# A small GpSimd operation ahead of every gather in layers 1 to 3 of a graph network

### What does this kernel compute?

```python
h = jnp.maximum(_layernorm(x, axis=-1), 0.0)
x = x + _L0_gnn_ref(h, ...)              # edge MLP times gathered rows, segment sum
...
# layer 1 (4 heads) and, in its form with 8 heads and self scores, layer 3
e = leaky_relu(es[src] + ed[dst], SLOPE)
m = jax.ops.segment_max(e, dst, num_segments=N)
ex = jnp.exp(e - m[dst])
alpha = ex / segment_sum(ex, dst)[dst]
out = jax.ops.segment_sum(alpha[:, :, None] * z[src], dst, num_segments=N)
...
# layer 2
h = x @ w_nbr
msgs = adj_vals[:, None] * h[edge_src]
agg = jax.ops.segment_sum(msgs, edge_dst, num_segments=x.shape[0])
return agg + x @ w_own + bias
```

### What was edited?

One `gate` operation runs ahead of every gather. Before, layers 1 and 3 had one ahead of the first and one ahead of the third gather of each four, and layer 2 had one ahead of the first. The gate tile grows so that each operation writes an element of its own, and the counts that ScalarE waits for follow the new number of operations.

```diff
@@ gather_indices (layer 2, ScalarE)
-                        act.wait_ge(s_gt, (k + ahead - u + 8) // 4)
+                        act.wait_ge(s_gt, k + ahead - u + 6)
@@ gather_rows (layer 2, GpSimd)
                 if j % 4 == 0:
-
-
                     pool.wait_ge(s_ib, (k - j) // 4 + j // 4 + 1)
-                    h = j // 4
-                    pool.tensor_tensor(gate[0:1, h:h + 1], gate[0:1, 4:5], gate[0:1, 4:5], ALU.mult).then_inc(s_gt, 1)
+                pool.tensor_tensor(gate[0:1, j:j + 1], gate[0:1, u:u + 1], gate[0:1, u:u + 1], ALU.mult).then_inc(s_gt, 1)
                 pool.indirect_dma_start(G[j][:, :], None, rows,
                                         bass.IndirectOffsetOnAxis(ap=ib[:, j:j + 1], axis=0)).then_inc(s_g[j], 16)
@@ edge_attention (layers 1 and 3)
-                ib, gate = se.sb("ib", [P, 2 * C], I32), se.sb("gate", [1, 6 * C4])
+                ib, gate = se.sb("ib", [P, 2 * C], I32), se.sb("gate", [1, 10 * C4])
@@ its GpSimd part
                                 for j in range(4 * q, 4 * q + 4):
-                                    if j % 4 == 2:
-                                        v = 4 * C4 + w
+                                    if j % 4:
+                                        v = 4 * C4 + 3 * w + j % 4 - 1
                                         pool.tensor_tensor(gate[0:1, v:v + 1], gate[0:1, 3 * C4:3 * C4 + 1], gate[0:1, 3 * C4:3 * C4 + 1], ALU.mult).then_inc(s_i, 1)
                                     pool.indirect_dma_start(G[:, par * C + j, 0:ROW], None, tab,
@@ its ScalarE part
-                                act.wait_ge(s_i, 2 * C4 * a_ + 1)
+                                act.wait_ge(s_i, 4 * C4 * a_ + 1)
@@ edge_sum
-                ib, gate = se.sb("ib", [P, u], I32), se.sb("gate", [1, 5])
+                ib, gate = se.sb("ib", [P, u], I32), se.sb("gate", [1, u + 1])
```

### What did one profiled run look like?

One profiled execution on the slowest core, in us unless ns is written; L12 is line 12 of the kernel. 1 busy time (PEld: TensorE's weight loads), 2 busy tenths in 40 slices (PEclk: granted clock), 3 DMA queues, 4 the chain that ended last, 5 costly groups with the idle time before them and its releaser, 6 DMA issues. The chain is left out here.

```text
span 6278.1 us, 81515 instructions
## 1 busy us (share of the span) xinstructions
PE 5021.0 (80%) x19641; PEld 3250.2 (52%) x19641; DVE 4724.9 (75%) x11231; ACT 2086.6 (33%) x5870; POOL 3858.6 (61%) x5285
## 2 busy tenths in 40 slices
PE   2999999999977778877668777777967777777586
PEld 1644444444466666666443343343455555555385
DVE  5699999999855777777755555555768888888766
ACT  2588888888732111111120000000211111111243
POOL 3455555555416888888567777776288777775001
PEclk9999999999987888788786767766968888888898
DMA  6532222222244444444233333334144433332201
GB/s 191 179 91 85 85 85 85 85 85 85 69 143 116 111 111 111 112 111 112 80 103 104 104 103 103 103 103 133 42 123 113 111 107 108 107 108 70 86 10 42
DMA packets 339124, 630.18 MB, mean 100 GB/s; under 512 B 95897, under 2 KB 208973, under 8 KB 338275
## 3 DMA queue, kind: packets, MB, share of 16 engines
q0 software_dynamic: 171200, 474.81, 26.9%
q1 hardware_dynamic: 153884, 137.48, 7.1%
q10 hardware_dynamic: 13616, 13.11, 0.6%
HBM read 553.77 MB, written 67.57 MB: 99 GB/s over the span
## 5 line engine op out<-in xcount | busy, mean ns | idle before, releaser
L290 POOL DMA_INDIRECT G<-table,ib x1760 | 1710.8, 972 | 410.5 <-issue 408.0
L554 PE MATMUL pM<-G,one 128*128 128x260 f32 (+1 forms) x3520 | 1182.5, 435 | 169.6 <-DVE G L413 147.4
L1339 POOL DMA_INDIRECT G<-table,srcI x880 | 831.7, 945 | 611.2 <-ACT zt L1363 574.7
L662 PE MATMUL pM<-G,one 128*128 128x256 f32 x1760 | 813.0, 569 | 249.4 <-issue 148.9
L193 POOL DMA_INDIRECT G<-table,ib x880 | 841.7, 956 | 235.0 <-issue 234.9
L424 DVE TENSOR_TENSOR acc<-acc,pM 128x260 f32 (+1 forms) x1760 | 755.5, 429 | 254.6 <-PE pM L554 182.4
L1466 PE MATMUL pM<-zt,one 128*128 128x512 f32 x1760 | 935.7, 613 | 3.5 <-DVE zt L1412 2.1
L1363 ACT ACTIVATE zt<-G,a4S 128x128 f32<-128x128 f32 x2640 | 856.9, 390 | 0.0
L554 PEld LDWEIGHTS pM<-G,one 128*128 128x128 f32 x3520 | 627.0, 217 | 324.4 <-DVE G L413 237.0
L662 PEld LDWEIGHTS pM<-G,one 128*128 128x128 f32 x1760 | 383.1, 261 | 665.9 <-DVE one L635 457.5
L413 DVE TENSOR_TENSOR G<-G,pX 128x256 f32<-128x256 f32 (+1 forms) x1320 | 655.3, 503 | 43.2 <-issue 43.2
(11 more groups left out here) (311 smaller groups left out, 6903.1 us busy)
## 6 DMA issues: line engine op xcount, KB each, us to landing
G<-table,ib POOLq DMA_INDIRECT x2640, 2.8
far<-step_rec SPq DMA_DIRECT2D x224, 64.0 KB
G<-table,srcI POOLq DMA_INDIRECT x880, 2.7
table<-row SPq DMA_DIRECT2D x100, 128.0 KB, 1.7
acc<-zero SPq DMA_DIRECT2D x21, 512.0 KB, 4.9
table<-row SPq DMA_DIRECT2D x50, 132.0 KB, 1.7
table<-row SPq DMA_DIRECT2D x50, 130.0 KB, 1.9
base<-aux SPq DMA_DIRECT2D x50, 128.0 KB, 1.8
```

What stands on the lines that cost most here:

```text
L290: pool.indirect_dma_start(G[:, par * C + j, 0:ROW], None, tab, bass.IndirectOffsetOnAxis(ap=ib[:, par * C + j:par * C + j + 1], axis=0)).t ...
L554: nc.tensor.matmul(pM[j % R][:, :], one[:, par * C + j, :], G[:, par * C + j, :], start=True, stop=True).then_inc(s_m, 1)
L662: nc.tensor.matmul(pM[j % R][:, :], one[j % R][:, :], G[j][:, :], start=True, stop=True).then_inc(s_m, 1)
L1339: pool.indirect_dma_start(G[:, k % GS, :], None, table[0], bass.IndirectOffsetOnAxis(ap=srcI[:, k:k + 1], axis=0)).then_inc(s_g[k % GS], 16)
```

### How fast was the old version?

| what | value |
|---|---|
| median of 3 runs | 6280.85 us (6276.25 to 6281.03) |
| the profiled execution | 6279.86 us, span 6278.1 us |
| GpSimd (POOL) busy | 3858.6 us, 61% of the span |
| TensorE (PE) busy | 5021.0 us, 80% |
| VectorE (DVE) busy | 4724.9 us, 75% |
| ScalarE (ACT) busy | 2086.6 us, 33% |
| DMA | 630.18 MB, mean 100 GB/s |
| layer 1, 1923 to 3080 us | PE 913.84, DVE 888.63, POOL 935.34 us busy; granted clock 0.79 |
| layer 2, 3240 to 4364 us | PE 878.78, DVE 622.86, POOL 883.27 us busy; granted clock 0.69 |
| layer 3, 4600 to 5750 us | PE 860.44, DVE 981.90, POOL 910.36 us busy; granted clock 0.83 |

### What was expected?

The prediction took GpSimd to set the pace of layers 1 and 2, with some slack in layer 3. Layer 1's 35 us, layer 2's 53 and layer 3's 3 made 91 us, so 6371 us, 8 chances in 10 between 6354 and 6390.

### Did it help?

The kernel now needs 1.6% more time.

The kernel takes 6376.46 us after the change (6373.31 to 6385.63, 8 runs), against 6280.94 us before (8 runs): ratio 1.0155, 95% interval 1.0143 to 1.0166, slower by 95.5 us. The profiled execution took 6382.85 us, its span is 6381.1 us.

What follows compares the result with a forecast made beforehand.

Steps and rivals of the forecast that it cites:

- GpSimd's pace: Layers 1 and 2: GpSimd's gathers set the pace, so added operations there count in full on the path.
- The price of one operation: Between gather ends: 1.25 us without the operation, 1.33 with it, so 0.08 us each, not its own 0.18.
- the 53 us forecast: Layer 2: 660 added operations at 0.08 us each, 53 us, in full on the path.
- layer 1, 440 x 0.08 = 35 us: Layer 1: 440 added operations at 0.08 us each, 35 us, in full on the path.
- Layer 3: slack first: Layer 3: 35 us more GpSimd work against 32.5 us of waiting for TensorE; 3 us taken, 35 at most.
- ScalarE's counts: ScalarE's waits with changed counts stand behind matmuls that come later than the gates, so they cost nothing.
- The rival: Layers 1 and 2 paced by TensorE and VectorE: added cost vanishes, time stays 6281 us; within 0.2% given 0.04.

### Why was the prediction right?

The forecast was 6371 us, slower by 91, from GpSimd's pace; it came out slower by 95.5 us. The mechanism held in all three layers, and one term of the sum was too small. Two slips of the sum are harmless: 6280.85 and 91 make 6372 and not 6371, and the parts given for the 1.33 us between the ends of two gathers (0.01, 0.18, 0.15 and 0.98) add up to 1.32, each being rounded; from end to end it is 1.33.

**The main cause: GpSimd's issuing of gathers is the pace of layers 1 and 2, and each added operation delays the next gather by 0.08 to 0.1 us.** It was said that GpSimd paces layers 1 and 2, since its gathers follow one another without a wait and TensorE ends a few microseconds behind the last one. (In layer 1 it was said that nothing holds the gathers back; they waited for TensorE for 2.1 us in all, which changes nothing.) Shown: with the operation ahead of every gather in layer 2 alone the kernel took 6337.84 us against 6281.2, and in layer 1 alone 6323.99 us. In both, only the layer that was edited grew (54.6 and 40.9 us from first to last gather), and GpSimd's rows account for the whole growth of both layers in the changed kernel (55.6 us of 55.5, and 42.2 of 42.1).

**The price of one operation.** It was taken from the ends of neighbouring gathers, 1.33 us with the operation and 1.25 us without, hence 0.08 us and not the 0.18 us that the operation lasts. Layer 2 measured 55.5 us for 660 operations in the changed kernel, 0.084 each, against the 53 us forecast. The reason for the low price is right too: a plain gather has 0.30 us of idle ahead of it, and a gather behind an operation only 0.15. Seam and operation add 0.20 us and the gap gives back 0.15; the other 0.036 us are the gather itself, which GpSimd takes longer to issue behind an operation (982 ns at the median, 947 without). With two operations ahead of each gather in layer 2, the second cost 0.149 us: the gap and the gather stayed as they were with one. So the first is cheap because it takes the place of a gap, and there is no fixed price per operation.

**The term that was mis-sized: layer 1, 440 x 0.08 = 35 us.** It measured 42.1 us in the changed kernel and 40.9 with layer 1 alone, some 0.095 us per operation. GpSimd's rows in the profiles before and after say where the excess sits: layer 1's gathers grew by 20.7 us in all, 0.047 us for each added operation, where layer 2's grew by 23.7 us for 660 (841.7 to 865.4 us), 0.036 each. The median gather behind an operation takes 982 ns in both layers; the excess is a tail, as 82 of layer 1's 880 gathers took over 1.01 us after the change and 8 of layer 2's, the 82 about three to each of 27 chunks of layer 1. The larger growth of the gathers is about 5 us of the 7; the rest is the rounding of the price, 0.084 taken as 0.08. The price was read in layer 2 and carried over to layer 1, where VectorE is busier (884 against 668 us in the stretches after). Why some gathers stretch there was not tested.

**Layer 3: slack first.** It was said that 35 us of added work would meet 32.5 us of GpSimd's waiting for TensorE, and that about 3 us would be left over. The 3 us were a choice and not worked out, so that they came near is in part luck; what is shown is that the slack is used up first. Layer 3 grew by 2.0 us in the changed kernel, and with the operation in layer 3 alone the kernel took 6284.73 us (ratio 1.0005, 0.9995 to 1.0015), while the 32.5 us of waiting vanished from GpSimd's rows. The same operation that costs 0.084 us in layer 2 costs nothing that can be measured here.

**ScalarE's counts.** It was said that ScalarE's waits for the operations come due before its waits for matmuls and so cost nothing. GpSimd waited 0.3 us for indices in layer 2 before and after, so they cost nothing; the profile after does put two of ScalarE's waits, 11.0 us in all, down to a small operation, against 1114.4 us for matmuls.

**The rival.** The strongest way out was that TensorE and VectorE paced layers 1 and 2 and GpSimd only kept up. The waits could have suggested it: in layer 2 before, TensorE is shown waiting 531.6 us for the selection matrix and 9.4 us for a gather. For layer 2 it fell: 880 operations more on VectorE in layer 2 left the kernel at 6287.35 us (ratio 1.0007, 0.9997 to 1.0016). With two operations per gather on GpSimd the profile shows TensorE waiting 693.6 us for the matrix and 11.1 us for gathers, though only GpSimd had been slowed; the name beside the wait is not what paces it. What stays fixed is the distance: a step's first matmul starts 2.84 us after its gather before, 2.87 us after the change and 2.87 us with two operations (medians of the 880 steps), and a gather's rows land 2.8 us after its start. Nor is it the selection matrices that slowed the layer, though they took longer after the change (403 ns on average against 355): with two operations per gather they took 346 ns while the layer lost 186.7 us. In layer 1 no other engine was slowed by itself; there the evidence is that GpSimd's rows account for the whole loss and that VectorE's waits for gathered rows rose from 53.5 to 91.6 us.

**TensorE's clock** was granted a little lower after (0.66 against 0.69 in layer 2, with matmuls at 591 against 569 ns on average). It set nothing that can be seen here: TensorE follows the gathers at the same 2.84 to 2.87 us in that layer, and the difference is covered by GpSimd's rows alone (gathers +23.7, operations +121.3, idle ahead of gathers -100.5, idle ahead of operations +11.1, together +55.6 of 55.5 us).

That GpSimd's stretch is the limit although the DMA engines are only 0.34 busy there fits the Trainium skill, Perfetto Trace Analysis, section "What "DMA-bound" means": a kernel can be bound on the sequencer of the engine that issues, whose track is then solid with DMA slices, and such a slice is the making of descriptors and not the movement. The trace agrees in part: a gather occupies GpSimd for 0.98 us of every 1.335 and its rows land 2.8 us after its start, while the rest of the pitch is the small operation and gaps. What GpSimd does in the 0.98 us no run here shows.

### What carries over to other kernels?

When an engine issues back to back with no wait in its rows, and its rows hold gaps that repeat ahead of every item, price an added instruction from end to end of neighbouring items with it and without it, not by its own duration: 0.18 us of busy time cost 0.084 us here for the first and 0.149 us for the second. Then ask of each stage whether that engine has waits to give: the same 440 operations cost 42 us in a layer with almost none (2.1 us) and 2 us in one with 32.5 us of them. Judge the pace by who follows whom at a fixed distance, and not by the engine that a wait is put down to.

### What did the runs show of the hardware beyond that?

A gather is itself longer behind a small operation. In layer 2 before the change, the 220 gathers behind one took 982 ns at the median and the 660 others 947. These 0.036 of the 0.084 us would be missed by one who looks only at the gap.

The small operation, 0.18 us as a rule, is now and then about twice as long or more: over 0.36 us in 9 of the 2640 of the changed kernel. One of them stands beside VectorE operations with two inputs in SBUF. VectorE and then GpSimd in layer 3 after:

```profile
5414.83 0.43 DVE L347 TENSOR_TENSOR e<-e,far 128x256 f32<-128x256 f32 x1
5415.29 0.42 DVE L349 SCALAR_TENSOR_TENSOR dK<-dK 128x256 f32<-128x256 f32 x1
```
```profile
5415.34 0.42 POOL L286 TENSOR_TENSOR gate<-gate 1x1 f32<-1x1 f32 x1
5415.91 1.12 POOL L287 DMA_INDIRECT G<-table,ib  x1 [0.15 <-issue]
```

VectorE's operation started 0.05 us earlier and ended at 5415.71, and GpSimd's ended at 5415.76. The Trainium skill, SBUF — State Buffer, section "SBUF: two separate sides", has VectorE's operations with two SBUF inputs and GpSimd's that read SBUF take one pair of ports in turn, each for its whole length; this row agrees in its timing, but it is one instance, and no run isolates it. On average such stretching is small: the operations of layer 3 after average 190 to 191 ns against 185 in layer 2, 5 us for 880 of them.

The reverse shows too: the selection matrices that VectorE builds in layer 2 average 355 ns before the change, 403 ns after it and 346 ns with two operations per gather. What sets this was not tested; GpSimd's rows account for the layer's whole loss without it.
